# One front block: GpSimd only gathers, gathers add to positions, a fused minimum, and k projected from mixed inputs

### Which function is being tuned?

```python
y = emb[x] + _pos_enc(seq_len, emb.shape[1])[None, :, :]
h = alpha * ((y - mean) / sigma + beta)         # sigma: std with ddof=1, + 1e-6
x = _layernorm(h)
xs = jnp.pad(x, ((0, 0), (1, 0), (0, 0)))[:, :-1]
xk = x * time_mix_k + xs * (1.0 - time_mix_k)   # xv, xr alike
K = jnp.einsum('btc,dc->btd', xk, Wk)           # V, R alike
def step(carry, kv_t):                          # scan over time
    ww = U + kt
    p = jnp.maximum(pp, ww)
    e1, e2 = jnp.exp(pp - p), jnp.exp(ww - p)
    y = (e1 * aa + e2 * vt) / (e1 * bb + e2)
    ww2 = pp + w
    p2 = jnp.maximum(ww2, kt)
    e1b, e2b = jnp.exp(ww2 - p2), jnp.exp(kt - p2)
    return (e1b * aa + e2b * vt, e1b * bb + e2b, p2), y
h = h + jnp.einsum('btc,dc->btd', sigmoid(R) * wkv, Wo)
```

### What was edited?

1. GpSimd only gathers. For quarters 4 to 7 the positions are copied from DRAM into `h` by four more loads of 512 KB, and the gather adds the embedding rows to them. Beta and alpha of these quarters are applied by VectorE.
2. The term 1 + exp(-R) is completed by ScalarE (an addition of one over 128x1024); VectorE's multiplication by it takes its minimum with 1e34 in the same instruction, and the separate minimum with 1e38 is gone.
3. k is no longer folded. VectorE makes `mix` = previous + (now - previous) * mix_k in four half-width operations for each half of a sequence (`mix_in`), and TensorE projects k from it with two products in place of four.

```diff
-        FOLDED = (0, 1, 2)
+        FOLDED = (1, 2)
...
-        folded = small("folded", 3 * 2 * W)
+        folded = small("folded", 2 * 2 * W)
...
+        dif = small("dif", S)
+        mix = small("mix", C * S)
...
+        SUMMED = 4
+        pos_placed = {q: sem(f"fr_pos_placed{q}") for q in range(SUMMED, HQ)}
+        plus_ready = sem("fr_plus")
...
+        def mixed(c, lo=0, n=S):
+            return mix[:, c * S + lo:c * S + lo + n]
...
+            for q in range(SUMMED, HQ):
+                sp.dma_start(h[:, q * HT * D:(q + 1) * HT * D].rearrange("p (n d) -> p n d", d=D),
+                             pos.rearrange("(n p) d -> p n d", p=P)[:, (q % 2) * HT:(q % 2 + 1) * HT, :]).then_inc(pos_placed[q], 16)
...
+                if n < SUMMED * HT:
+                    pool.indirect_dma_start(out=tile_of(n), out_offset=None, in_=emb,
+                                            in_offset=bass.IndirectOffsetOnAxis(ap=tok_idx[:, n:n + 1], axis=0),
+                                            ).then_inc(rows_in[n // HT], 16)
+                else:
+                    if n % HT == 0:
+                        pool.wait_ge(pos_placed[n // HT], 16)
+                    pool.indirect_dma_start(out=tile_of(n), out_offset=None, in_=emb,
+                                            in_offset=bass.IndirectOffsetOnAxis(ap=tok_idx[:, n:n + 1], axis=0),
+                                            compute_op=ALU.add).then_inc(rows_in[n // HT], 16)
...
-            pool.wait_ge(zeroed, 2 * C + 6)
...
-            def pool_place(q):
-                pool.wait_ge(rows_in[q], 16 * HT)
-                lo = q * HT * D
-                pool.tensor_tensor(h[:, lo:lo + HT * D], h[:, lo:lo + HT * D], pos_sb[:, (q % 2) * HT * D:(q % 2 + 1) * HT * D],
-                                   ALU.add).then_inc(pool_placed, 1)
-
-            def pool_scale(q):
-                pool.wait_ge(z_ready, q + 1)
-                hq = h[:, q * HT * D:(q + 1) * HT * D].rearrange("p (n d) -> p n d", d=D)
-                spread = lambda v: v[:, :].unsqueeze(1).to_broadcast([P, HT, D])
-                pool.tensor_tensor(hq, hq, spread(beta_all), ALU.add).then_inc(pool_beta, 1)
-                pool.wait_ge(pool_beta, q - BY_POOL + 1)
-                pool.tensor_tensor(hq, hq, spread(alpha_all), ALU.mult).then_inc(pool_affine, 1)
-
-            for q in range(BY_POOL, HQ):
-                pool_place(q)
-            for q in range(BY_POOL, HQ):
-                pool_scale(q)
...
                     for m in range(NC):
                         k = d * U + i * NC + m
                         if i == 0 and d == 0:
-                            pe.wait_ge(t_read, AT["X", b, (m + 1) * C - 1] + 1)
+                            pe.wait_ge(mix_ready, b * NC + m + 1)
                         need(pe, kvr_ready, b * (C * U) + k - 1)
-                        terms = [(fold(i, when, c, d * P, P), xt_of(b, c, when, m * CHUNK, CHUNK)) for when in range(2) for c in range(C)]
+                        terms = ([(weight(0, c, d * P, P), mixed(c, m * CHUNK, CHUNK)) for c in range(C)] if i not in FOLDED else
+                                 [(fold(i, when, c, d * P, P), xt_of(b, c, when, m * CHUNK, CHUNK)) for when in range(2) for c in range(C)])
                         for x, (lhs, rhs) in enumerate(terms):
                             last = pe.matmul(ps_p[:, (k % 2) * CHUNK:(k % 2 + 1) * CHUNK], lhs, rhs,
                                              start=(x == 0), stop=(x == len(terms) - 1))
...
-            pe.wait_ge(folds, 3 * 2 * C)
+            pe.wait_ge(folds, 2 * 2 * C)
+            pe.wait_ge(t_read, Q)
...
                 need(act, projected, (b - 1) * (C * U))
+                need(act, mix_ready, (b - 1) * NC)
...
                         act.activation(chan(i, d, m * CHUNK, CHUNK), src, ACT.Copy).then_inc(kvr_ready, 1)
                     else:
                         act.activation(chan(i, d, m * CHUNK, CHUNK), src, ACT.Exp, scale=-1.0).then_inc(kvr_ready, 1)
+                if i == 2:
+                    act.wait_ge(kvr_ready, b * (C * U) + (d + 1) * U)
+                    act.activation(chan(2, d), chan(2, d), ACT.Identity, bias=1.0).then_inc(plus_ready, 1)
...
             def place(q):
-                if q >= BY_POOL:
-                    dve.wait_ge(pool_placed, q - BY_POOL + 1)
-                else:
-                    dve.wait_ge(rows_in[q], 16 * HT)
+                dve.wait_ge(rows_in[q], 16 * HT)
+                if q < SUMMED:
                     lo = q * HT * D
                     s.step(dve.tensor_tensor(h[:, lo:lo + HT * D], h[:, lo:lo + HT * D], pos_sb[:, (q % 2) * HT * D:(q % 2 + 1) * HT * D], ALU.add))
                 statistics(q, y_stats, y_mv, y_stat)
@@ -586,15 +583,27 @@
                                          in1=few(rstd, q), op0=ALU.mult, op1=ALU.mult).then_inc(ready, 1)
 
             def affine(q):
-                if q >= BY_POOL:
-                    dve.wait_ge(pool_affine, q - BY_POOL + 1)
-                else:
-                    dve.wait_ge(z_ready, q + 1)
-                    hq = h[:, q * HT * D:(q + 1) * HT * D].rearrange("p (n d) -> p n d", d=D)
-                    spread = lambda v: v[:, :].unsqueeze(1).to_broadcast([P, HT, D])
-                    s.step(dve.tensor_tensor(hq, hq, spread(beta_all), ALU.add))
-                    s.step(dve.tensor_tensor(hq, hq, spread(alpha_all), ALU.mult))
+                dve.wait_ge(z_ready, q + 1)
+                hq = h[:, q * HT * D:(q + 1) * HT * D].rearrange("p (n d) -> p n d", d=D)
+                spread = lambda v: v[:, :].unsqueeze(1).to_broadcast([P, HT, D])
+                s.step(dve.tensor_tensor(hq, hq, spread(beta_all), ALU.add))
+                s.step(dve.tensor_tensor(hq, hq, spread(alpha_all), ALU.mult))
                 statistics(q, h_stats, h_mv, h_stat)
...
+            def mix_in(b, m):
+
+                dve.wait_ge(t_read, AT["X", b, (m + 1) * C - 1] + 1)
+                need(dve, mix_ready, b * NC + m)
+                if b > 0:
+                    dve.wait_ge(projected, (b - 1) * (C * U) + U + NC)
+                for c in range(C):
+                    part = dif[:, c * CHUNK:(c + 1) * CHUNK]
+                    last = dve.tensor_tensor(part, xt_of(b, c, 1, m * CHUNK, CHUNK), xt_of(b, c, 0, m * CHUNK, CHUNK), ALU.subtract)
+                s.step(last)
+                for c in range(C):
+                    last = dve.scalar_tensor_tensor(out=mixed(c, m * CHUNK, CHUNK), in0=dif[:, c * CHUNK:(c + 1) * CHUNK], scalar=col(0, c),
+                                                    in1=xt_of(b, c, 0, m * CHUNK, CHUNK), op0=ALU.mult, op1=ALU.add)
+                last.then_inc(mix_ready, 1)
...
-                dve.wait_ge(kvr_ready, b * (C * U) + (d + 1) * U)
-                s.step(dve.scalar_tensor_tensor(out=denom[:, :], in0=er, scalar=1.0, in1=denom[:, :],
-                                                op0=ALU.add, op1=ALU.mult))
-                dve.tensor_scalar_min(denom[:, :], denom[:, :], 1e38).then_inc(denom_ready, 1)
+                dve.wait_ge(plus_ready, b * C + d + 1)
+                dve.scalar_tensor_tensor(out=denom[:, :], in0=one_more, scalar=1e34, in1=denom[:, :],
+                                         op0=ALU.min, op1=ALU.mult).then_inc(denom_ready, 1)
...
             place(3)
+            mix_in(0, 0)
+            mix_in(0, 1)
             scale_y(2)
             scale_y(3)
             dve.wait_ge(decay_ready, 2)
...
                 if b < B - 2:
                     place(2 * b + 4)
                     place(2 * b + 5)
+                if b < B - 1:
+                    mix_in(b + 1, 0)
+                    mix_in(b + 1, 1)
                 recurrence(b, 1)
```

More of the change, by code:

```diff
@@ L154, in front @@
         xn_ready, xr_ready, t_made, t_read = (sem("fr_" + x) for x in ("xn_ready", "xr_ready", "t_made", "t_read"))
-        projected, kvr_ready = (sem("fr_" + x) for x in ("projected", "kvr_ready"))
+        mix_ready, projected, kvr_ready = (sem("fr_" + x) for x in ("mix_ready", "projected", "kvr_ready"))
         max_ready, arg_ready, exp_ready, relu_ready = (sem("fr_" + x) for x in ("max", "arg", "exp", "relu"))
@@ L158, in front @@
         out_ready, added = sem("fr_out"), sem("fr_added")
-        pool_placed, pool_beta, pool_affine = (sem("fr_pool_" + x) for x in ("placed", "beta", "affine"))
-        BY_POOL = 4
+        SUMMED = 4
+        pos_placed = {q: sem(f"fr_pos_placed{q}") for q in range(SUMMED, HQ)}
+        plus_ready = sem("fr_plus")
         block = ctx.enter_context(nc.Block())
@@ L227, in _ @@
             for n in range(NT):
-                pool.indirect_dma_start(out=tile_of(n), out_offset=None, in_=emb,
-                                        in_offset=bass.IndirectOffsetOnAxis(ap=tok_idx[:, n:n + 1], axis=0),
-                                        ).then_inc(rows_in[n // HT], 16)
+                if n < SUMMED * HT:
[8 more added lines that the diff above has]
```

(23 more changed lines are left out.)

### Where does the old version spend its time?

How to read it: one execution, slowest core, us unless ns; L and a number is a source line. 1 busy time by engine, 2 the same in 40 slices (tenths; PEclk the granted TensorE clock), 3 DMA queues, 4 the chain that set the end, 5 groups by cost and what they waited for, 6 DMA issues and landing times. The chain is left out here.

```text
span 1840.6 us, 29960 instructions
## 1 busy us (share of the span) xinstructions
PE 1592.9 (87%) x8511; PEld 865.4 (47%) x8521; DVE 1253.8 (68%) x2458; ACT 1025.6 (56%) x1520; POOL 411.7 (22%) x655
## 2 busy tenths in 40 slices
PE   2988996479999957979999999999999999615997
PEld 1454564279999933442333233233233321504996
DVE  5998988834444353649888888888888891774221
ACT  5456454434444435645777677777677779404442
POOL 7221100045555420001111111111111110002553
PEclk9988997589999979998999999999999999856998
DMA  5000000622221257560333323322233313495332
GB/s 147 6 1 23 1 24 23 206 94 71 71 69 67 67 150 182 132 139 8 56 55 55 56 55 55 56 55 55 56 55 55 55 60 112 139 260 76 107 104 71
DMA packets 89520, 143.96 MB, mean 78 GB/s; under 512 B 23780, under 2 KB 49124, under 8 KB 89220
## 3 DMA queue, kind: packets, MB, share of 16 engines
q1 hardware_dynamic: 71224, 87.61, 22.2%
q0 software_dynamic: 18160, 54.70, 9.5%
HBM read 87.98 MB, written 48.25 MB: 74 GB/s over the span
## 5 line engine op out<-in xcount | busy, mean ns | idle before, releaser
L2008 DVE TENSOR_REDUCE mx<-at_pr 128x2 f32<-128x512 f32 x960 | 607.8, 686 | 88.9 <-PE at_pr L1896 88.7
L1975 ACT ACTIVATE at_ex<-at_pk 128x1024 f32<-128x1024 f32 x512 | 496.4, 1021 | 184.2 <-PE at_pk L1910 180.2
L1896 PE MATMUL at_pr<-at_k,at_q 96*128 96x512 bf16 x960 | 333.4, 388 | 10.6 <-issue 6.0
L1910 PE MATMUL at_pk<-at_q,at_k 108*128 108x512 bf16 x1024 | 305.5, 381 | 0.9 <-ACT at_ex L1975 0.2
L1920 PE MATMUL at_pv<-at_ex,at_v 128*32 128x512 f32 x2048 | 273.1, 605 | 0.6 <-ACT at_ex L1975 0.6
L1083 PE MATMUL x_ph<-x_xt,x_w_now 128*128 128x128 f32 x1760 | 217.8, 278 | 0.0
L1896 PEld LDWEIGHTS at_pr<-at_k,at_q 96*128 96x128 bf16 x960 | 95.1, 99 | 253.0 <-DVE mx L2008 152.2
L1083 PEld LDWEIGHTS x_ph<-x_xt,x_w_now 128*128 128x128 f32 x1760 | 208.8, 195 | 0.1
L1092 PE MATMUL x_py<-l_w_sb,x_hidt 128*128 x880 | 208.1, 379 | 0.0
L294 PE MATMUL fr_pp<-fr_xt,fr_folded 128*128 128x512 f32 x384 | 177.3, 621 | 12.1 <-ACT fr_kvr L452 12.1
L1092 PEld LDWEIGHTS x_py<-l_w_sb,x_hidt 128*128 128x128 f32 x880 | 158.9, 190 | 17.4 <-issue 0.4
(11 more groups left out here) (312 smaller groups left out, 1824.3 us busy)
## 6 DMA issues: line engine op xcount, KB each, us to landing
l_w_sb<-in_L_ffn_W SPq DMA_DIRECT2D x32, 512.0 KB, 9.8
qk_groups<-qk_parts SPq DMA_DIRECT2D x32, 384.0 KB, 4.6
at_q<-qk_groups SPq DMA_DIRECT2D x96, 128.0 KB, 4.2
at_k<-qk_groups SPq DMA_DIRECT2D x96, 128.0 KB, 6.6
contexts<-at_raw POOLq DMA_DIRECT2D x31, 256.0 KB, 3.3
c_y<-y POOLq DMA_DIRECT2D x14, 512.0 KB, 5.9
at_v<-v_all SPq DMA_DIRECT2D x16, 272.0 KB, 8.1
xn<-xn_out SPq DMA_DIRECT2D x8, 512.0 KB, 2.9
```

Source lines behind the costliest of these rows:

```text
L1896: pe.matmul(ps_r[:, r * CHUNK:(r + 1) * CHUNK], qs[u][0:QROWS, j * S + t * P:j * S + (t + 1) * P], ks[u][0:QROWS, j * S + half * CHUNK:j * ...
L1910: last = pe.matmul(ps_k[:, j * CHUNK:(j + 1) * CHUNK], ks[u][:, j * S + kt * P:j * S + (kt + 1) * P], qs[u][:, j * S + half * CHUNK:j * S ...
L1975: act.activation(ex[:, at:at + 2 * CHUNK], ps_k[:, pair * 2 * CHUNK:(pair + 1) * 2 * CHUNK], ACT.Exp).then_inc(exp_done, 1)
L2008: dve.tensor_reduce(mx[:, to:to + 2], ps_r[:, r * CHUNK:(r + 1) * CHUNK] .rearrange("p (k c) -> p k c", c=KEYS), AX_X, ALU.max).then_inc(m ...
```

### How fast was the old version?

| what | value |
|---|---|
| median of three | 1850.7 us |
| the profiled execution: its time, its span | 1842.2 us, 1840.6 us |
| busy over the span: TensorE, VectorE, ScalarE, GpSimd | 87%, 68%, 56%, 22% |
| granted TensorE clock, mean | 0.926 |
| busy in the first 260 us: TensorE, VectorE, ScalarE, GpSimd | 206.0, 222.8, 136.7, 67.1 us |
| of these, from 60 to 80 us | 17.5, 19.7, 16.6, 0.0 us |

### What happened to the run time?

The edit cost 1.2% of the run time.

The changed kernel took 1872.05 us against 1853.07 us for the kernel before (medians of four runs each); the ratio is 1.0118 with a 95% interval of 1.0095 to 1.0141. It is slower by 19.0 us or 1.0% by the medians and by 1.2% by the ratio, outside the forecast range of 1839 to 1858 us.

The account below looks back on a forecast made before the run. VectorE was taken to bound the front block; 22.5 and about 5 us removed against 10 and 20 added gave +2 us, with little from TensorE expected on the path: 1850 us, no change that counts, range 1839 to 1858.

Parts of the forecast that it names:

- The sum: Front block, VectorE's time: work removed against work added by the change, forecast at +2 us, near nothing.
- the five groups named: Front block: five groups of VectorE operations stretched whenever GpSimd adds or multiplies, forecast to lose 22.5 us by that.
- A half-width operation: VectorE's mixes: eight of four such operations, estimated at 0.63 us each, 20 us added.
- that the waits would about balance: Front block: some of VectorE's gain returns as waits, though earlier waits for reciprocals and router statistics shrink; no separate size.
- The forecast's premise: Front block: VectorE bounds it, instructions back to back, waits of a few microseconds in all; TensorE busy about four fifths.
- The forecast's own sentence on how it could be slower: VectorE waits 4 us for transposes in three sequences, for reciprocals in two places: +20 us, 1871 us; slower by over 0.5%: 0.13.
- The saved 30 us of k's products: TensorE loses half of k's products, a sixth of 177.3 us, 30 us; little of it expected on the path.
- ScalarE's additions of one: Front block, ScalarE: eight additions of about 1 us each, forecast to fill idle time mostly.
- The position loads: Front block: four loads forecast to crowd the first gathers by 1 or 2 us.

### Why was the prediction wrong?

The kernel was forecast at 1850 us, no change; it came out at 1872, slower by a little over 1%.

**The main cause.** VectorE does hardly more work than before (busy 287.6 us of the front in place of 286.2), but it waits 17 us more, because what the change took off it lay in the shadow of a chain over three engines (a sequence's second recurrence, that of its second channel half, on VectorE, its exponentials and the copy of the next sequence's k on ScalarE, that sequence's v on TensorE, and back to ScalarE for the first guess of the reciprocal, which VectorE's division needs), and what the change put on it stands ahead of that chain. With the mixes taken out and k folded into the weights again, the rest of the change kept, the kernel took 1847.6 us against 1851.9 for the kernel before, a ratio of 0.9984 (0.9966 to 1.0002), and the front block ended at 332.7 us against 332.9 before and 352.0 with the change. So the mixes, with the short projection of k that goes with them, cost 19.3 us of front, and the release from GpSimd, the fused minimum and beta and alpha on VectorE together gave next to nothing.

**VectorE's work: sized rightly.** The sum was +2 us. Measured: stretched operations -24.5 (22.5 in the five groups named, 2 in a sixth), the minimum -5, beta and alpha +10, mixes 8 x 2.75 = +22: +2.5 us. A half-width operation took 0.69 to 0.75 us, where the forecast had 0.63.

**The step that failed: that the waits would about balance.** The forecast said that some of VectorE's gain would return as waits, but that the waits before would shrink too, and put the net near zero or below. They shrank by 7.6 us (those for the router's statistics, 9.9 to 7.3, the first reciprocals, 3.5 to none, and the normalisation, 2.8 to 1.3), and new ones came to 24.6: 14.6 more for the reciprocal's guess (4.3 to 18.9), 4.5 for the transposes ahead of the second sequence's mix, 3.3 for the router's mean, 0.9 for an exponential, 1.3 for gathered rows. The net is +17 us, and with +2.5 of work that makes the front's 19.2 us to within half a microsecond. The forecast's premise, that VectorE ran back to back with waits of a few microseconds in all, was a misreading as well: from 20 us to the end of the front it waited 27 us in the kernel before.

**Why the waits grew so much.** From the start of the first sequence's second recurrence to the end of the reciprocal's guess the kernel before took 28.1 us, through ScalarE's exponentials, its standardising, the copy of k and TensorE's v; VectorE, stretched by GpSimd for 8.4 us, reached the division 2.9 us after the guess. Only these 2.9 us were to be had by taking the stretch away; the rest became idle time. In the second sequence 8.0 us of stretch ended 1.3 us after the guess. The last 8.1 us lay ahead of the first recurrence: without them and without the mixes it started 6.6 us earlier (53.6 against 60.1) and still came no sooner to the first product with its exponentials (66.7 against 66.4). With beta and alpha put back on GpSimd, four of VectorE's operations in the first of these chains took 13.1 us in place of 4.9, VectorE was busy 6.3 us longer over the front, and the front got 6.9 us shorter in its one profile. The Trainium skill, "GPSIMD Engine Reference", section 1 (Specifications), names the contention of GpSimd with VectorE's operations that read two inputs from SBUF; the traces agree (1.23 us alone, 3.25 beside GpSimd). What it costs the kernel is another matter.

**The place of the mixes.** Those of the second to fourth sequences stand in VectorE's order ahead of the second recurrence of the sequence before, which starts the chain, and so delay what follows. Moved right behind that recurrence, with the same instructions on every engine, they gave back 8.2 us of front, and the kernel took 1861.9 us, 0.5% more than before. The mixes of the first sequence cost hardly anything: without them the first recurrence started 2.4 us earlier (53.6 against 56.0), and 0.2 us of that were left at its first product (66.7 against 66.9). The forecast's own sentence on how it could be slower had this mechanism, the wait for transposes and for the reciprocals behind v, at +20 us and 1871 us; the error was to hold it for unlikely. It priced the waits at 4 us in each of five places; they were 4.5 in one for transposes (not three) and 7.6, 7.5 and 3.3 in three for the reciprocal. That its 1871 us lies so near the 1872 is in part luck, as it let none of the old waits shrink.

**TensorE.** The saved 30 us of k's products were rightly held to be off the path, but they were not 30: the projections fell by 15.3 us (177.3 to 162.0). k's took 38.3 us where half its products at the old pace make 29.6, and v's and r's took 123.7 in place of 118.2, two thirds of 177.3. In the first sequence TensorE sat idle for 10.3 us ahead of v, the granted clock fell to 0.50 (1.2 GHz), and v's first half was taken 6.2 us after the copy of k ended in place of 3.4. In the second sequence the kernel before had the same loss (6.2 us, clock 0.50 from 176 to 184 us). The Trainium skill, "TensorE: Matmul & The Clock Gate", Part 1, says that the slow state is the default and that activity releases it; the rows agree, with 0.50 after the idle and 1.00 from 120 us on, v's products having run without a gap since 111.9. With TensorE kept busy by repeating k's last products the waits for the reciprocal fell by 5.3 us in all and the front by 2.4: a part of the loss, not its cause.

**ScalarE's additions of one** were held to fill idle time. Mostly they do, but in the first sequence two of them (1.06 us each) stand ahead of copies that VectorE waits for in the end: one (at 64.25) right ahead of the copy of the router's mean, for which VectorE waits 3.3 us, and one (at 88.72) ahead of the copy behind which the transposes for the second sequence's mix begin. Much of the rest of these waits stands behind TensorE's r, copied at 63.62 and 88.09. So the 4 us by which the first recurrence starts earlier (56.0 against 60.1) were gone at the next step (66.9 against 66.4). No run left the additions out alone. **The position loads** cost VectorE 1.3 us of waiting for gathered rows, within the forecast 1 to 2, but at 35.7 us the changed kernel was only 0.2 us behind.

### What carries over to other kernels?

A stretched operation is worth what its end delays, not its stretch: measure, for the same stretch of time, how long the other engines need from the same start to the next meeting point (28.1 us here), and only what VectorE takes beyond that can be won. Work added to a nearly full engine is cheap inside such a shadow and can cost nearly its full length ahead of the operation that starts the chain; here moving the same instructions behind that operation was worth 8 us of front. Making TensorE's stage shorter when it waits on a copy anyway bought idle time here, and in the first sequence its next products then started at the lower clock (0.50 after 10.3 us idle).

### What was not expected of the hardware?

Beside GpSimd, VectorE's full-width operations of two inputs kept GpSimd's pace: with beta and alpha put back on GpSimd they took 3.19 to 3.37 us while GpSimd's took 3.2 to 3.3. In the kernel before, the two engines ended in turn in the same place: GpSimd at 105.69, VectorE at 106.77, GpSimd at 108.98, VectorE at 110.06. An operation of one input went the same way there (0.69 to 2.73 us). Elsewhere in the kernel before it was otherwise: one addition of beta took 9.30 us beside GpSimd's four additions of positions, 9.3 us together, and ended 1.1 us after the last of them.

A gather that adds to its destination took longer than a plain one: the median from issue to landing was 3.9 us for the 16 that add, 3.3 for the 16 plain ones of the changed kernel, which run beside the position loads, and 2.8 for the 32 of the kernel before. GpSimd was busy for 1.57 us on each that adds and for 0.95 on a plain one (medians), and the packets of the queue that carries the gathers rose from 1536 to 2928 up to 60 us. No wait of VectorE for these later rows shows.
